# Masking the second score tile of two attention stages on VectorE alone

### What is the reference?

```python
# first layer: causal, last 128 keys, plus every 64th key and query
local_ok = (rel <= 0) & (rel >= -(lw - 1))
allowed = (local_ok | key_global | query_is_global) & (rel <= 0)
scores = jnp.where(allowed, scores, jnp.float32(-1000000000.0))
w = jax.nn.softmax(scores, axis=-1)
out = jnp.einsum('bhtk,bhkd->bhtd', w, v)
...
# second layer, local part: the last 32 keys, in blocks of 32 queries
base = (j > i) & (j <= i + W)
sc = jnp.where(mask[None, None], sc, -jnp.inf)
p = jax.nn.softmax(sc, axis=-1)
out = jnp.einsum('bhnij,bhnjd->bhnid', p, Vw)
```

### Which lines change?

The product with the mask is gone, so the first key tile's score product opens its PSUM bank itself, and VectorE's minimum is done for both key tiles of a step. The semaphore that the value products wait on counts four cuts in place of two.

```diff
-                        def masks(k):
-                            t = t_step(k)
-                            if t:
-                                w = t_cols[t[1]]
-                                pe.matmul(t_bank(("t", k, 0))[:, 0:w], identb[:, :], M(t_mask)[:, 0:w], start=True, stop=False, skip_group_check=True)
...
                                     pe.matmul(o_ps[:, 0:w], kx[u % 2][rows(h), j * P:(j + 1) * P],
-                                              up[u % 2][rows(h), j * P:j * P + w], start=(n == 1), stop=True,
+                                              up[u % 2][rows(h), j * P:j * P + w], start=True, stop=True,
                                               skip_group_check=True).then_inc(t_full, 1)
...
-                            pe.wait_ge(cut_ready, 2 * (NT * u + j) + 2)
+                            pe.wait_ge(cut_ready, 4 * (NT * u + j) + 4)
...
                         for k in range(K_END):
-                            masks(k)
                             scores(k)
...
                             u, j, _ = t_step(k)
-                            h = heads_of(t_step(k))[1]
-                            at = et[h][(NT * u + j) % 3][:, 0:t_cols[j]]
-                            dve.wait_ge(t_taken, T_AT["t", k, 1] + 1)
                             if k == 8 + LAG:
                                 dve.wait_ge(keep_set, 1)
-                            dve.tensor_tensor(at, at, keep_at[:, 0:t_cols[j]], ALU.min).then_inc(cut_ready, 1)
+                            for n, h in enumerate(heads_of(t_step(k))):
+                                at = et[h][(NT * u + j) % 3][:, 0:t_cols[j]]
+                                dve.wait_ge(t_taken, T_AT["t", k, n] + 1)
+                                dve.tensor_tensor(at, at, keep_at[:, 0:t_cols[j]], ALU.min).then_inc(cut_ready, 1)
```

### Where does the old version spend its time?

How to read it: one execution, slowest core, us unless ns; L and a number is a source line. 1 busy time by engine, 2 the same in 40 slices (tenths; PEclk the granted TensorE clock), 3 DMA queues, 4 the chain that set the end, 5 groups by cost and what they waited for, 6 DMA issues and landing times. The chain is left out here.

```text
span 4857.7 us, 67789 instructions
## 1 busy us (share of the span) xinstructions
PE 4011.3 (83%) x20144; PEld 2192.2 (45%) x20144; DVE 3603.6 (74%) x11339; ACT 2026.1 (42%) x4275; POOL 1682.9 (35%) x1642
## 2 busy tenths in 40 slices
PE   7999766999886788878878878754899979997799
PEld 4555322555552365655655656532233323332344
DVE  5777534787434699999999999954798958998211
ACT  2444322343223344444444444432566645664332
POOL 2222000332000144444444444410777747775000
PEclk9999767898567777777878878766899989999899
DMA  2000000000000000000000000000222212221000
GB/s 85 2 2 2 1 0 0 2 2 2 0 0 5 0 1 1 1 1 1 1 1 1 1 1 1 1 0 0 64 70 70 70 35 70 70 68 44 0 6 11
DMA packets 42631, 84.31 MB, mean 17 GB/s; under 512 B 4561, under 2 KB 8657, under 8 KB 42065
## 3 DMA queue, kind: packets, MB, share of 16 engines
q1 hardware_dynamic: 42032, 73.81, 4.9%
q10 hardware_dynamic: 288, 6.73, 0.3%
HBM read 77.90 MB, written 2.62 MB: 17 GB/s over the span
## 5 line engine op out<-in xcount | busy, mean ns | idle before, releaser
L1009 PE MATMUL bank<-a2kT,a2qx 128*128 128x32 f32 (+37 forms) x1024 | 513.0, 654 | 289.5 <-ACT a2ex L1159 289.5
L1280 POOL TENSOR_TENSOR a2ex<-a2ex,a2rest 128x512 f32<-128x512 f32 (+5 forms) x264 | 322.2, 1248 | 805.6 <-ACT a2rest L1170 805.6
L1136 DVE MATCH_REPLACE8 a2rest<-a2top,a2rest 128x40 f32<-128x40 f32 (+49 forms) x1440 | 600.1, 425 | 0.0
L1132 DVE MAX8 a2top<-a2rest 128x8 f32<-128x40 f32 (+49 forms) x1440 | 520.1, 425 | 0.0
L1033 PE MATMUL bank<-a2v,a2et 128*128 128x129 f32 (+10 forms) x2560 | 417.9, 298 | 25.2 <-ACT a2et L1181 25.2
L1009 PEld LDWEIGHTS bank<-a2kT,a2qx 128*128 128x128 f32 x1024 | 245.2, 297 | 422.7 <-issue 306.6
L1181 ACT ACTIVATE a2et<-bank 128x512 f32<-128x512 f32 (+2 forms) x344 | 186.8, 567 | 531.3 <-PE bank L1026 531.0
L1033 PEld LDWEIGHTS bank<-a2v,a2et 128*128 128x128 f32 (+10 forms) x2560 | 337.5, 193 | 101.3 <-ACT a2et L1181 47.5
L1968 POOL TENSOR_TENSOR mbbu<-mbdtu,mbbs 128x1024 f32<-128x1024 f32 x128 | 299.8, 2356 | 128.2 <-DVE mbhs L2004 103.8
L1968 POOL TENSOR_TENSOR mfbu<-mfdtu,mfbs 128x1024 f32<-128x1024 f32 x128 | 299.4, 2353 | 125.7 <-DVE mfhs L2004 104.1
L2004 DVE TENSOR_TENSOR_SCAN mbhs<-bank,mbbu 128x512 f32<-128x512 f32 x256 | 298.2, 1206 | 34.8 <-POOL mbbu L1968 34.8
(11 more groups left out here) (504 smaller groups left out, 8826.4 us busy)
## 6 DMA issues: line engine op xcount, KB each, us to landing
mfbs<-mfb_rows SPq DMA_DIRECT2D x128, 256.0 KB, 3.2
mbbs<-mbb_rows SPq DMA_DIRECT2D x128, 256.0 KB, 3.2
wts<-w_dram ACTq DMA_DIRECT2D x1, 5995.0 KB, 19.5
xT<-xT_dram SPq DMA_DIRECT2D x1, 2048.0 KB, 25.6
out_dram<-t8xn SPq DMA_DIRECT2D x8, 256.0 KB, 2.3
cst<-consts_dram SPq DMA_DIRECT2D x1, 986.0 KB, 19.4
mask<-masks_dram SPq DMA_DIRECT2D x1, 934.0 KB, 21.2
f_wi<-ints_dram ACTq DMA_DIRECT2D x1, 576.0 KB, 4.6
```

Source lines behind the costliest of these rows:

```text
L1009: pe.matmul(s_ps[k][:, at:at + w], qx[X % 2][:, n, :, :].rearrange("p h q -> p (h q)"), kT[X // NG % 2][:, 0:w], start=True, stop=False, s ...
L1132: dve.max(top[p][:, r, n, :], tile_of(rest[p], k, at, i)).then_inc(found, 1)
L1136: dve.match_replace(left, top[p][:, r, n, :], left, TAKEN).then_inc(replaced if r < ROUNDS - 1 else taken, 1)
L1280: pool.tensor_tensor(ex[X % 2][:, at], ex[X % 2][:, at], rest[X % 2][:, at], ALU.subtract).then_inc(kept, 1)
```

### What were the times without the change?

| | |
|---|---|
| time, median of three | 4862.51 us |
| time of the profiled execution | 4859.55 us |
| its span | 4857.7 us |
| TensorE busy | 4011.3 us (83%) |
| VectorE busy | 3603.6 us (74%) |
| ScalarE busy | 2026.1 us (42%) |
| GpSimd busy | 1682.9 us (35%) |

### What was expected?

The prediction took TensorE to pace both attention stages before the change and VectorE after it. Adding 14 us (first stage) and 41 us (local), 55 us in all, to 4862.5 gave about 4917 us, range 4866 to 4985.

### Faster or slower?

New time over old: 1.033, so slower.

The kernel after takes 5004.63 us, the median of three runs (4997.16 to 5053.99), against 4862.51 us: a ratio of 1.033, with a 95% interval from 1.0224 to 1.0436. It is slower by some 142 us, far more than was forecast. The profiled execution took 5004.63 us with a span of 5002.9 us, 145.2 us more than the span before.

A forecast was written before the change was run, and what follows sets the result against it.

The forecast's parts named there:

- VectorE, with its second cut, becomes the pace in both stages: Both attention stages: VectorE replaces TensorE as the pace, TensorE's saving is not seen, nothing else in the program changes.
- the 3% forecast for the stage: First attention stage: VectorE's 377 us of work plus 15 us idle gives about 391 in place of 380 us.
- The second cut at about 0.40 us: VectorE in both stages: each second cut adds 0.40 us (first) or 0.39 us (local), avoiding what lengthened the long cuts.
- the 0.3 us at which the forecast saw the kernel becoming faster: Rival, both stages: second cut fits VectorE's idle time, TensorE saves 0.2 us a step, near 4800 us; chance of faster 0.12.
- TensorE's saving of about 40 us a stage: TensorE, each stage: dropping one mask product a step really saves 0.15 to 0.2 us over 256 steps.
- The sum of 14 us for the first stage and 41 for the local one: Both attention stages: VectorE's added cuts lengthen them by 14 and 41 us, 55 us in all.
- 11%: Local stage: VectorE's 322 us of work plus some 12 us idle gives 334 in place of 300 us.

### Why was the prediction wrong?

The main cause of the measured outcome is TensorE's granted clock: in the first attention stage it is 0.88 after the change against 1.00 before, in the local attention stage 0.65 against 0.91, and these stages grow by 51.6 and 88.9 us, 140.5 of the 145.2 us that the whole profiled execution lost. In slices of 5 us at the place where it first falls the clock reads either 1.00 or 0.50, 2.4 or 1.2 GHz. The Trainium skill, TensorE: Matmul & The Clock Gate, section "What's actually happening", says that a hardware block sets the clock by how busy the array has recently been, and names these two rates; on the rates those slices agree.

- **That the clock costs the time, and not only goes with it.** Local stage: with the mask products taken out and VectorE left at one cut a step, no engine had more to do, yet the stage went from 353.7 to 398.1 us while the clock went from 0.91 to 0.71; within that run, 32 steps took 52.9 us at a clock of 0.68 and the next 32, with the same work, 43.1 us at 0.96. First stage: in the changed kernel 32 steps took 61.3 us at full clock and 77.0 us at 0.71, against 60.0 us before the change; and one extra, useless product on TensorE for every two steps of the changed kernel brought the clock from 0.88 to 0.99 and the stage from 511.9 down to 490.4 us. The figures of each kernel are from one profiled execution.
- **The step that failed: VectorE, with its second cut, becomes the pace in both stages, and nothing else changes.** It held at most while the clock was full: between 100 and 300 us of the first stage VectorE was busy for 185.7 of 200 us and progress fell by 2.3%, near the 3% forecast for the stage. Once the clock fell, VectorE was busy for 156.5 of 200 us and progress was 18% lower; in the local stage it was busy for 346.0 of 442.6 us. TensorE at the lower clock was the pace there, and the forecast had kept TensorE's speed as it was.
- **The second cut at about 0.40 us, because it would not meet again what held the long ones.** The price was too high and the reason wrong. The 256 second cuts added 80 and 70 us to VectorE's busy time in the two stages, 0.31 and 0.27 us each, near the 0.3 us at which the forecast saw the kernel becoming faster. But the narrow cuts stayed at 536 ns (first stage) and 669 ns (local) with twice the count, and two of them took 2.10 us beside GpSimd's products of 1.04 and 1.09 us. With those products 8 columns wide in place of 512, the narrow cuts took 288 and 286 ns, the first stage was back at a clock of 0.99 and at 450.8 us, and the whole kernel at 4885.34 us against 5004.63. So in the first stage the fall needs GpSimd's wide products: just before it a cut is held, the next maxima come late, and TensorE waits for them (busy for 3.99 of 5 us). That this wait sets off the fall is not shown, as slices with 3.84 and 3.79 us before it were not followed by one. The Trainium skill, SBUF — State Buffer, section "SBUF: two separate sides", calls the port pair that VectorE and GpSimd share an exclusive lock, held for a whole instruction, also against a VectorE operation with two inputs in SBUF; the cut is one, and the 2.10 us agree.
- **TensorE's saving of about 40 us a stage.** Oversized, and in the local stage of the wrong sign. Without the mask products, and with one cut, the first stage gained 16.9 us at a clock of 0.99, or 0.07 us for each of 256 products, most of which the profile shows with 281 ns. In the local stage the same removal cost 44.4 us, by the clock; even 32 steps at 0.96 took 43.1 us, no less than the 43.0 at full clock before.
- **The sum of 14 us for the first stage and 41 for the local one.** The stages gave 51.6 and 88.9. In the first stage the second cut with the mask products kept cost 27.5 us and the removal of the products with one cut gained 16.9, each at a clock of 0.99; together 10.6 us, close to the 14. The other 41 us appear only when both are done, together with the clock of 0.88. In the local stage the second cut alone cost 96.9 us and the removal alone 44.4, and each brings the clock down (0.67 and 0.71), so they do not add. The 41 us were forecast for VectorE's work; the one stretch of the local stage that ran at full clock with and without the change, 19 steps with two extra products on TensorE ahead of each value step, took 32.7 against 31.8 us, 3% more and not 11%.

What stays open: what exactly brings the clock down, and why it fell at 335 us of the first stage and not after earlier waits as long; what the second cut would cost over a whole local stage at full clock; and how much of the 53 us that the local stage gained with GpSimd's products short came through the clock.

### What carries over to other kernels?

Before taking work from TensorE, or giving work to an engine that feeds it, look at the granted clock of that stage. The local stage here already read 0.91, and a lighter TensorE made it 44 us longer; the first stage read 1.00 and stayed at 0.99 under either half of the change, but not under both. To see what the clock costs, compare stretches of equal work in one trace at both levels. An instruction that is held beside GpSimd is held again when there are two of it. And taking mask products away at 281 ns apiece gave back 0.07 us each even at a clock of 0.99: TensorE's busy time fell by only 24.8 us for 256 of them, so most of their length had overlapped other products.

### What did the runs show of the hardware that was not expected?

The clock can fall without TensorE standing still for long. With the mask products gone and one cut, TensorE was busy for 9.04 of the 10 us before the clock fell in one stretch of the local stage, and for 9.66 of the 10 us in which it fell. In the changed kernel's first stage two slices of 5 us with only 3.84 and 3.79 us of TensorE's work were not followed by a fall, and one with 3.99 was. Giving back no less work in another place need not bring the clock back: with one extra product of 512 columns for every two steps the first stage went to 0.99, but the local one only from 0.65 to 0.69, and with two to 0.75, while the same two in the kernel before gave 0.98.
